# Expert weights loaded over dead tensors, conv taps in two parts, one more scatter unit ahead: a one-core adaLN block on Trainium2

## The chip, the cores and the metric

The kernel runs on one core of a Trainium2 chip. The metric is device microseconds of one execution; a time of a kernel is the median of its runs. The engines are called as the profile calls them: PE (TensorE, the matmuls), DVE (VectorE), ACT (ScalarE), POOL (GpSimd) and SP (SyncE, which here only issues DMAs). Each works through its own instructions in order and waits on semaphores for the others.

## The reference

One block on x of 4 batches, 1024 tokens and 128 features: layer norm and modulation, a mixer (second layer norm, projection to 2 x 256, causal depthwise convolution with 4 taps, a linear scan with a state of 16, gate, projection back), and then a mixture of 16 experts, in which each expert picks its 32 best tokens of each batch.

```python
h = _layernorm(x) * (1 + ca) + sa
# mixer on h
xn = _layernorm(h, ln_gamma, ln_beta)
x_part, z = split(einsum('bld,ed->ble', xn, W_in))
x_conv = silu(causal_depthwise_conv(x_part, conv_w, conv_b))      # 4 taps
state = state @ A.T + u_t @ Bm.T                                  # u_t = x_part at step t
out = (xc_t + state @ Cm) * sigmoid(z_t)
x = x + ga * (h + out @ W_out.T)
# experts
h = _layernorm(x) * (1 + cb) + sb
probs = softmax((silu(h @ router_w1) @ router_w2).transpose(0, 2, 1))
weights, idx = top_k(probs, 32)                                   # per batch and expert
val = (silu(h[idx] @ w1) * (h[idx] @ w2)) @ w3                    # per expert
x = x + gb * scatter_add(idx, val * normalised weights)
```

## The kernel before

The tokens of a batch lie as 128 chunks (partitions) of 8 steps. All work is fp32 in SBUF; only the one-hot scatter at the end uses bf16, each value being split into three parts (`parts`). The five engines have one program each, written out by hand in order.

**First stretch (about 10 to 70 us).** Per batch: DVE takes moments, POOL makes `rstd` and `neg_shift` (`power`) and modulates (`modulated`), ACT normalises (`first_norm` to `xhat`, `second_norm` to `xn`), PE transposes `xn`, ACT copies it to `xn_t`, and PE projects it in 512-column pieces into four PSUM banks. ACT empties each piece of the x half twice: L634 copies it to `u`, L637 writes the last tap, `conv_w * x + conv_b`, to `conv`. `u` has room for 3 steps of halo in front of its 8 steps; L636 copies the last three steps, shifted by one chunk, into that halo. DVE then adds the other three taps (`conv_tap`, L1175), each one instruction over 1024 elements: tap s reads `u` s steps back, and the halo gives what came from the chunk before. A tap waits on a semaphore for the tap before it. `u` exists once for all batches (two halves m), so ACT writes batch b's half when batch b-1's taps of that half are done. The scan's products (`scan_product`) run on PE during batch 3, with DVE copies and batch 3's taps between them.

**Output stretch (about 87 to 122 us).** Eight units (batch, half): PE applies the states (`states_out`, with `c_block` and `y1`) and projects (`project`, with `wout_g`); DVE gates, adds and takes moments; ACT normalises, modulates and applies the router's silu. SP stores the normalised rows to `norm_rows` and x1 to `sum_rows` in DRAM.

**Selection (about 127 to 143 us).** DVE picks the 32 best per expert and half batch in rounds of eight; PE and ACT merge halves and make weights.

**Experts and scatter (from 143 us).** POOL gathers the chosen rows by 16 indirect DMAs (`gather`, four per group of four experts). PE transposes a group (`pick_transposes`), ACT modulates it (`chosen_norm`), PE multiplies by w1 and w2 (L1096), ACT and DVE gate, PE multiplies by w3. Group 0 goes out by `row_out`, and POOL adds its rows to `sum_rows` by four indirect DMAs with accumulation (`add_rows`), each after the landing of the one before. Groups 1 to 3 go through `expert_out`; DVE weights them (`expert_value`) and ACT and POOL take turns to split them into three parts (`part`, `remainder`; `lo_ready` counts finished groups). PE scatters them with one-hot matrices (`scatter`, 12 matmuls per unit and group). The order of the scatters is a hand-written loop: the first EARLY = 3 units of group 1 between two experts, and after the last expert the first AHEAD = 6 units group by group, then the remaining units with all their groups. DVE adds the result to rows read back from `sum_rows` (`sum_read`), and SP stores the output.

**Expert weights.** SP loads three pieces of 128 KB per expert into `experts`, which has 8 slots. Experts 0 to 7 load at the start. Expert 8 + i waits until expert i's first product is done (`ffn_mm`) for w1 and w2, and until its group is through w3 (`row_out_mm`, `eout_mm`) for w3. SP's program then waits for `summed`, reads `sum_rows` back and stores.

## Time and profile before

| what | value |
|---|---|
| timed runs, median of 3 | 205.55 us (204.18 to 205.83) |
| profiled execution, its own time | 203.25 us |
| its span, first to last instruction | 201.5 us |
| mean granted TensorE clock | 0.89 of 2.4 GHz |
| busy: PE, DVE, ACT, POOL | 158.1, 141.4, 119.9, 106.3 us |
| bytes moved by DMA | 19.49 MB, mean 97 GB/s |

A busy share over the whole span says little here, as each stretch has its own limit. The chain of work that ended last is read backwards from the last instruction; a timeline row has start, duration, engine, line and, in brackets, how long the engine stood idle before it and what ended that. Rows of one line in a row are merged, with their count.

### The profile page before, as it was taken

What the parts mean: (1) busy time and instruction counts of PE and PEld (TensorE: products, weight loads), DVE (VectorE), ACT (ScalarE), POOL (GpSimd) and SP (SyncE); (2) the same over time, 40 slices, a digit from 0 to 9 for tenths busy, and PEclk for the clock granted to TensorE, in tenths of its full rate; (3) what the DMA queues carried; (4) which work ended last, traced back from release to release, by engine and by line L of the source; (5) the groups of instructions that cost most, each with busy time, mean ns of one, the idle gap of its engine ahead of it and who ended that gap; (6) DMA issues with size and microseconds to landing.
All of it is one profiled execution on the core that took longest, in us unless ns stands there. A gap on an engine that the chain in (4) does not pass through costs nothing.

```text
span 201.5 us, 3851 instructions
## 1 busy us (share of the span) xinstructions
PE 158.1 (78%) x1302; PEld 114.2 (57%) x1302; DVE 141.4 (70%) x414; ACT 119.9 (60%) x275; POOL 106.3 (53%) x110
## 2 busy tenths in 40 slices
PE   0667599499589899979999997630385899899794
PEld 0443363344154476559997684200345899789794
DVE  3599949979989649894599996869588255242083
ACT  2277889989998994371558998812432352553200
POOL 5584999926923000194779996000477774563400
PEclk9996579759999999985699999995559699999999
DMA  5969910000000000000114323500015359615746
GB/s 160 341 199 257 259 59 0 0 3 0 0 0 0 0 5 2 0 5 0 67 57 174 121 104 125 192 0 0 13 52 159 92 138 256 169 19 166 255 172 250
DMA packets 15075, 19.49 MB, mean 97 GB/s; under 512 B 2512, under 2 KB 9936, under 8 KB 15056
## 3 DMA queue, kind: packets, MB, share of 16 engines
q1 hardware_dynamic: 13968, 17.94, 27.3%
q0 software_dynamic: 1088, 1.31, 3.2%
q8 instruction: 10, 0.16, 0.4%
q14 instruction: 9, 0.07, 0.1%
HBM read 12.69 MB, written 6.55 MB: 96 GB/s over the span
## 4 chain that ended last, share of the span: by engine, by line
PE 52%; ACT 20%; issue 12%; POOL 7%; DMA 5%; DVE 3%; SPq 1%; POOLq 0%; DVEq 0%; ACTq 0%
PE bank L979 10%; PE bank L1077 8%; PE bank L1096 6%; PE bank L869 6%; ACT xn L539 6%; ACT xhat L539 5%; PE bank L965 4%; POOL gate_z L496 4%; PE bank L1061 3%; ACT conv L637 3%; DMA y<-in_w_mod 2%; PE bank L897 2%; DMA gate_z<-norm_rows,slot_row 2%; PE bank L884 2%; PE bank L951 2%
## 5 line engine op out<-in xcount | busy, mean ns | idle before, releaser
L1175 DVE SCALAR_TENSOR_TENSOR conv<-u,vec,conv 128x1024 f32<-128x1024 f32 x24 | 38.2, 1600 | 5.4 <-ACT conv L637 4.9
L412 POOL TENSOR_TENSOR rstd<-var,minus_half 128x8 f32<-128x8 f32 (+1 forms) x16 | 21.3, 1331 | 20.8 <-DVE var L1160 14.0
L496 POOL DMA_INDIRECT gate_z<-norm_rows,slot_row x16 | 16.8, 1049 | 22.5 <-DVE slot_row L1367 17.9
L979 PE MATMUL bank<-wout_g,y 128*128 128x128 f32 x128 | 19.7, 318 | 0.4 <-DVE y L1291 0.4
L869 PE MATMUL bank<-xn_t,win_t 128*128 128x512 f32 x32 | 19.0, 708 | 1.0 <-ACT xn_t L564 1.0
L979 PEld LDWEIGHTS bank<-wout_g,y 128*128 128x128 f32 x128 | 18.2, 226 | 2.0 <-DVE y L1291 0.7
L539 ACT ACTIVATE xhat<-hs,neg_shift,rstd 128x128 f32<-128x128 f32 x28 | 11.5, 482 | 10.7 <-POOL neg_shift L414 10.7
L1077 PE MATMUL bank<-gate_z,conv 128*128 128x128 bf16 x288 | 16.6, 219 | 1.6 <-issue 1.6
L1096 PE MATMUL bank<-gate_z,experts 128*128 128x128 f32 x128 | 17.0, 287 | 0.9 <-issue 0.9
L1077 PEld LDWEIGHTS bank<-gate_z,conv 128*128 128x128 bf16 x288 | 16.1, 98 | 2.1 <-issue 2.1
L1096 PEld LDWEIGHTS bank<-gate_z,experts 128*128 128x128 f32 x128 | 15.8, 201 | 1.8 <-issue 1.8
L897 PE MATMUL bank<-xn_t,win_t 128*128 128x512 f32 x32 | 16.2, 617 | 0.0
L855 PE MATMUL bank<-ident,xn 128*128 128x128 f32 x32 | 7.0, 358 | 8.0 <-ACT xn L539 8.0
L463 POOL IOTA xn_t<- 128x1024 f32 x1 | 1.0, 1038 | 22.9 <-PE bank L897 22.9
L440 POOL TENSOR_TENSOR hs<-xhat,scale_a 128x512 f32<-128x512 f32 x7 | 11.5, 1644 | 2.5 <-ACT xhat L539 2.4
L539 ACT ACTIVATE xn<-hs,neg_shift,rstd 128x128 f32<-128x128 f32 x32 | 12.7, 488 | 0.0
L442 POOL TENSOR_TENSOR hs<-hs,shift_a 128x512 f32<-128x512 f32 x7 | 12.4, 1765 | 0.5
L637 ACT ACTIVATE conv<-bank,vec 128x512 f32<-128x512 f32 x16 | 12.4, 772 | 0.0
L539 ACT ACTIVATE xhat<-xs,neg_shift,rstd 128x128 f32<-128x128 f32 x28 | 11.4, 494 | 0.8 <-POOL neg_shift L414 0.8
L634 ACT ACTIVATE u<-bank 128x512 f32<-128x512 f32 x16 | 9.4, 587 | 4.3 <-PE bank L869 4.3
L649 ACT ACTIVATE gate_z<-bank 128x512 f32<-128x512 f32 x16 | 9.2, 586 | 4.6 <-PE bank L897 4.6
L749 ACT ACTIVATE gate_z<-bank 128x256 f32<-128x256 f32 x16 | 6.0, 382 | 9.8 <-PE bank L1096 9.8
(209 smaller groups left out, 357.9 us busy)
## 6 DMA issues: line engine op xcount, KB each, us to landing
experts<-in_w SPq DMA_DIRECT2D x48, 128.0 KB, 3.0
norm_rows<-xhat SPq DMA_DIRECT2D x8, 256.0 KB, 2.1
sum_rows<-hs SPq DMA_DIRECT2D x8, 256.0 KB, 2.2
hs<-sum_rows SPq DMA_DIRECT2D x8, 256.0 KB, 5.1
out<-hs SPq DMA_DIRECT2D x7, 256.0 KB, 2.1
xs<-in_x SPq DMA_DIRECT2D x3, 512.0 KB, 6.8
xs<-in_x SPq DMA_DIRECT2D x2, 256.0 KB, 3.4
y<-in_w_mod SPq DMA_DIRECT2D x1, 384.0 KB, 4.6
```

The source lines that it names most:

```text
L412: ins = pool.tensor_tensor(r, var[:, kind, b, j0:j0 + n], minus_half[:, 0:n], ALU.pow)
L440: order.after(pool.tensor_tensor(hs[:, b, tiles], xhat[:, tiles, :], per_row(scale_a, b, HALF), ALU.mult))
L442: pool.tensor_tensor(hs[:, b, tiles], hs[:, b, tiles], per_row(shift_a, b, HALF), ALU.add).then_inc(h_ready, 1)
L496: pool.indirect_dma_start(out=picked[:, t // B, t % B, :], out_offset=None, in_=norm_rows, in_offset=bass.IndirectOffsetOnAxis(ap=slot_row ...
L539: ins = act.activation(dst(j), src(j), ACT.Identity, scale=rstd[:, kind, b, j0 + j:j0 + j + 1], bias=neg_shift[:, kind, b, j0 + j:j0 + j + 1])
L637: act.activation(conv[:, m, b, hf * W:(hf + 1) * W], src[:, :], ACT.Identity, scale=conv_w[:, CONV_TAPS * (m + 1) - 1:CONV_TAPS * (m + 1)] ...
L869: pe.matmul(take_bank(n)[:, :], win_t[:, m * P:(m + 1) * P], xn_t[:, b % 2, hf * HALF:(hf + 1) * HALF, :], start=True, stop=True).then_inc ...
L897: pe.matmul(take_bank(n)[:, :], win_t[:, INNER + m * P:INNER + (m + 1) * P], xn_t[:, b % 2, hf * HALF:(hf + 1) * HALF, :], start=True, sto ...
L979: ins = pe.matmul(out_bank[k1 % 2][:, k * D:(k + 1) * D], y_pair[:, k1 % 2, k // 2, m, (k % 2) * CH:(k % 2 + 1) * CH], wout_g[:, b, m, :], ...
L1077: ins = pe.matmul(dest[:, k * D:(k + 1) * D], onehot[:, g, b, j * CH:(j + 1) * CH], parts[:, g, i, b, :], start=(g == DG and k == tiles[0] ...
L1096: ins = pe.matmul(ffn_bank[e % FFN_BUFS][:, (half * FH + f) * P:(half * FH + f + 1) * P], experts[:, s, at:at + P], picked_t[:, g % 2, q], ...
L1175: dve.scalar_tensor_tensor(out=acc, in0=u[:, m, HALO - s:HALO - s + STEPS, :], scalar=conv_w[:, CONV_TAPS * (m + 1) - 1 - s:CONV_TAPS * (m ...
```

## The change

**Taps in two parts.** `u` loses its halo, and with it go ACT's L636 and a small memset on POOL. A tap is two instructions on DVE: one for the s steps that look into the chunk before (127 chunks), one for the other 8 - s steps.

**Weights.** `u`, `shift_a` and `scale_a`, `c_block`, `wout_g`, and `y1` and `carry1` become views of five larger tensors (`over_*`), and experts 8 to 15 are loaded over them, each into a place of its own: 8 to 11 when the last `xn` and the last tap are done, 12 to 15 after the last projection and SP's stores of rows.

**Order.** AHEAD is 7; `second_norm(0)` stands ahead of the `into_pad` copy on ACT.

```diff
-            def load_expert_in(e):
-                if e >= SLOTS:
-                    sp.wait_ge(ffn_mm, e - SLOTS + 1)
...
-            def load_expert_out(e):
-                if e >= SLOTS and e % G == 0:
-                    if g < DG:
-                        sp.wait_ge(row_out_mm, G * (g + 1))
-                    else:
-                        sp.wait_ge(eout_mm, g - DG + 1)
...
+            def load_expert(e):
+                sp.dma_start(weights[e][:, 0:DFF], w1[e]).then_inc(in_expert[e], 16)
+                sp.dma_start(weights[e][:, DFF:2 * DFF], w2[e]).then_inc(in_expert[e], 16)
+                sp.dma_start(weights[e][:, 2 * DFF:].rearrange("p (f d) -> p f d", f=FH), w3[e]).then_inc(
+                    in_expert_out[e], 16)
             for e in range(SLOTS):
+                load_expert(e)
+            sp.wait_ge(xn_ready, 2 * B)
+            sp.wait_ge(conv_done, 2 * B)
+            for e in range(SLOTS, SLOTS + 4):
+                load_expert(e)
...
+            sp.wait_ge(out_mm, UNITS)
+            for e in range(SLOTS + 4, E):
+                load_expert(e)
             sp.wait_ge(summed, 16 * DE)
...
-            pool.memset(u[:, :, 0:HALO, 0:1], 0.0).then_inc(const_ready, 1)
...
+            second_norm(0)
             act.wait_ge(pow_mm, 5)
             act.activation(into_pad[:, PAD:], small_bank[:, 0:P], ACT.Copy).then_inc(pow_ready, 1)
-
-            second_norm(0)
...
-                        act.activation(u[:, m, HALO + hf * HALF:HALO + (hf + 1) * HALF, :], tiles, ACT.Copy)
-                        if hf == 1:
-                            act.activation(u[:, m, 0:HALO, 1:], tiles[:, HALF - HALO:, 0:CH - 1], ACT.Copy)
+                        act.activation(u[:, m, hf * HALF:(hf + 1) * HALF, :], tiles, ACT.Copy)
...
-            EARLY, AHEAD = 3, 6
+            EARLY, AHEAD = 3, 7
...
-                dve.scalar_tensor_tensor(out=acc, in0=u[:, m, HALO - s:HALO - s + STEPS, :],
-                                         scalar=conv_w[:, CONV_TAPS * (m + 1) - 1 - s:CONV_TAPS * (m + 1) - s],
-                                         in1=acc, op0=ALU.mult, op1=ALU.add
-                                         ).then_inc(tap_done if s < CONV_TAPS - 1 else conv_done, 1)
+                tap = conv_w[:, CONV_TAPS * (m + 1) - 1 - s:CONV_TAPS * (m + 1) - s]
+                same, chunk_on = (acc[:, s:, :], u[:, m, 0:STEPS - s, :]), (acc[:, 0:s, 1:], u[:, m, STEPS - s:, 0:CH - 1])
+                for out, seen in (chunk_on, same):
+                    ins = dve.scalar_tensor_tensor(out=out, in0=seen, scalar=tap, in1=out, op0=ALU.mult, op1=ALU.add)
+                ins.then_inc(tap_done if s < CONV_TAPS - 1 else conv_done, 1)
```

The rest of the diff gives the views and `weights[e]` their places, one semaphore to each expert, and lowers the counts of `const_ready` by the memset that is gone.

On ACT, where it empties batch 0's x half, the rows before are these (`xhat` is the first norm of a later batch, L564 the copy of the transposed batch):

```order
L617 ACTIVATE into_pad<-bank 128x128
L539 ACTIVATE xn<-hs,neg_shift,rstd 128x128 x8
L564 ACTIVATE xn_t<-bank,vec 128x512 x2
L634 ACTIVATE u<-bank 128x512
L637 ACTIVATE conv<-bank,vec 128x512
L634 ACTIVATE u<-bank 128x512
L636 ACTIVATE u<-bank 128x3x127
L637 ACTIVATE conv<-bank,vec 128x512
L539 ACTIVATE xhat<-xs,neg_shift,rstd 128x128 x4
```

In the change the same place reads:

```order
L611 ACTIVATE bin_w<-bank 16x128
L535 ACTIVATE xn<-hs,neg_shift,rstd 128x128 x8
L614 ACTIVATE into_pad<-bank 128x128
L560 ACTIVATE xn_t<-bank,vec 128x512 x2
L627 ACTIVATE over_u<-bank 128x512
L628 ACTIVATE conv<-bank,vec 128x512
L627 ACTIVATE over_u<-bank 128x512
L628 ACTIVATE conv<-bank,vec 128x512
L535 ACTIVATE xhat<-xs,neg_shift,rstd 128x128 x4
```

The copy of three steps by 127 chunks is gone (it stood once per half m and batch), and `into_pad` has moved behind `xn`.

On DVE, the taps of one batch before, between the moments of two batches:

```order
L1159 TENSOR_SCALAR neg_mean<-mean_var 128x8
L1160 TENSOR_SCALAR var<-mean_var 128x8
L1175 SCALAR_TENSOR_TENSOR conv<-u,vec,conv 128x1024 x6
L1152 BN_STATS st<-hs 128x6 x8
L1157 BN_AGGR mean_var<-st 128x2 x8
```

And in the change, the three taps of one half (the other half's follow in the same form):

```order
L1148 TENSOR_SCALAR var<-mean_var 128x8
L1166 SCALAR_TENSOR_TENSOR conv<-over_u,vec,conv 128x127
L1166 SCALAR_TENSOR_TENSOR conv<-over_u,vec,conv 128x896
L1166 SCALAR_TENSOR_TENSOR conv<-over_u,vec,conv 128x2x127
L1166 SCALAR_TENSOR_TENSOR conv<-over_u,vec,conv 128x768
L1166 SCALAR_TENSOR_TENSOR conv<-over_u,vec,conv 128x3x127
L1166 SCALAR_TENSOR_TENSOR conv<-over_u,vec,conv 128x640
```

Six rows of 1024 elements have become twelve, whose elements sum up to almost the same.

On SP, before, from the last stores of rows to the reads back (in brackets the semaphores waited for):

```order
L351 DMA norm_rows<-xhat 128x512 [waits last_norm_ready]
L355 DMA sum_rows<-hs 128x512 [waits x1_ready]
L355 DMA sum_rows<-hs 128x512
L332 DMA experts<-in_w 128x256 [waits ffn_mm]
L333 DMA experts<-in_w 128x256
...
L343 DMA experts<-in_w 128x256 [waits row_out_mm]
L343 DMA experts<-in_w 128x256 x3
...
L343 DMA experts<-in_w 128x256 [waits eout_mm]
...
L380 DMA hs<-sum_rows 128x512 [waits summed]
```

And in the change, from the loads behind the taps on:

```order
L337 DMA over_u<-in_w 128x256 [waits conv_done,xn_ready]
L338 DMA over_u<-in_w 128x256
L339 DMA over_u<-in_w 128x256
...
L350 DMA norm_rows<-xhat 128x512 [waits last_norm_ready]
L354 DMA sum_rows<-hs 128x512 [waits x1_ready]
L354 DMA sum_rows<-hs 128x512
L337 DMA over_c<-in_w 128x256 [waits out_mm]
L338 DMA over_c<-in_w 128x256
L339 DMA over_c<-in_w 128x256
...
L377 DMA hs<-sum_rows 128x512 [waits summed]
```

All 24 loads now stand ahead of the selection, and nothing stands between the stores of rows and the reads back that waits for an expert.

## Rows read from the trace of the kernel before

**Rows 1.** Page, part 4: chain that ended last, shares by engine.

```profile
PE 52%; ACT 20%; issue 12%; POOL 7%; DMA 5%; DVE 3%; SPq 1%; POOLq 0%; DVEq 0%; ACTq 0%
```

**Rows 2.** Timeline, ACT, first stretch: start us, us, line, operation, [idle before].

```profile
20.81 3.19 ACT L539 ACTIVATE xn<-hs,neg_shift,rstd 128x128 f32<-128x128 f32 x8
...
32.73 0.52 ACT L636 ACTIVATE u<-bank 128x381 f32<-128x381 f32 x1
33.10 0.82 ACT L637 ACTIVATE conv<-bank,vec 128x512 f32<-128x512 f32 x1
...
65.02 3.17 ACT L539 ACTIVATE xn<-hs,neg_shift,rstd 128x128 f32<-128x128 f32 x8
```

**Rows 3.** Timeline, PE: the gathers' transposes, same columns.

```profile
150.20 0.33 PE L1030 MATMUL bank<-ident,gate_z 128*128 128x128 f32 x1 [0.59 <-DMA gate_z<-norm_rows,slot_row]
...
156.90 1.09 PE L1022 MATMUL bank<-ident,gate_z 128*128 128x128 f32 x4 [2.86 <-DMA gate_z<-norm_rows,slot_row]
...
163.05 0.60 PE L1022 MATMUL bank<-ident,gate_z 128*128 128x128 f32 x4
```

**Rows 4.** Timeline, PE: scatters of the first units, and at the end.

```profile
179.07 2.17 PE L1077 MATMUL bank<-gate_z,conv 128*128 128x128 bf16 x36 [0.47 <-issue]
...
190.44 8.20 PE L1077 MATMUL bank<-gate_z,conv 128*128 128x128 bf16 x144 [1.18 <-issue]
```

**Rows 5.** Waits, ACT: who waited for whom: us in total, times, longest.

```profile
ACT u L634 <- PE bank L869: 4.3, 6, 1.7
```

**Rows 6.** Timeline, POOL, first stretch: neg_shift of batches 0 and 3.

```profile
20.57 0.20 POOL L414 TENSOR_TENSOR neg_shift<-neg_mean,rstd 128x8 f32<-128x8 f32 x1
...
61.46 0.71 POOL L414 TENSOR_TENSOR neg_shift<-neg_mean,rstd 128x8 f32<-128x8 f32 x1
```

**Rows 7.** Timeline, DVE, first stretch and scan.

```profile
45.67 4.83 DVE L1175 SCALAR_TENSOR_TENSOR conv<-u,vec,conv 128x1024 f32<-128x1024 f32 x3 [1.79 <-ACT conv L637]
...
78.84 1.29 DVE L1242 SCALAR_TENSOR_TENSOR wout_g<-wout_t,gates 128x128 f32<-128x128 f32 x6
```

**Rows 8.** Line L1175, batch 1: count, ns min/median/max, first and last start.

```profile
L1175 DVE SCALAR_TENSOR_TENSOR conv<-u,vec,conv x6: 1286/2176/2293, 45.7 to 55.0; 128x1024 f32<-128x1024 f32 x6
```

**Rows 9.** Timeline, POOL: gathers 3, 7 and 11.

```profile
147.67 0.98 POOL L496 DMA_INDIRECT gate_z<-norm_rows,slot_row  x1 [0.31 <-issue]
...
152.96 1.32 POOL L496 DMA_INDIRECT gate_z<-norm_rows,slot_row  x1 [0.31 <-issue]
...
158.77 0.94 POOL L496 DMA_INDIRECT gate_z<-norm_rows,slot_row  x1 [0.30 <-issue]
```

**Rows 10.** Timeline, SP: first late load; reads back.

```profile
152.29 0.34 SPq L332 DMA_DIRECT2D experts<-in_w  x1
...
182.41 3.68 SPq L380 DMA_DIRECT2D hs<-sum_rows  x8
```

**Rows 11.** Stretches: length, busy us by engine, granted clock, DMA share, GB/s.

```profile
154.10:156.90 2.80, 0.00 (x0) 0.00 (x0) 1.06 (x3) 0.37 (x1) 2.19 (x3) 1.00 0.84 259
...
157.00:160.30 3.30, 3.30 (x16) 3.30 (x17) 1.35 (x3) 1.50 (x4) 2.38 (x4) 0.50 0.17 49
...
198.00:199.00 1.00, 0.64 (x12) 0.47 (x9) 0.42 (x2) 0.00 (x0) 0.00 (x0) 1.00 1.02 375
```

**Rows 12.** Timeline, PE, first stretch: first transposes of batches 1 and 2.

```profile
37.50 1.11 PE L855 MATMUL bank<-ident,xn 128*128 128x128 f32 x4 [2.40 <-ACT xn L539]
...
53.91 0.66 PE L855 MATMUL bank<-ident,xn 128*128 128x128 f32 x4 [1.66 <-ACT xn L539]
```

**Rows 13.** Page, part 2: granted clock, tenths, 40 slices of 5.04 us.

```profile
PEclk9996579759999999985699999995559699999999
```

**Rows 14.** Timeline, POOL: second, third and fourth row addition.

```profile
167.28 1.62 POOL L507 DMA_INDIRECT sum_rows<-conv,sum_row  x1 [0.30 <-issue]
173.63 1.58 POOL L507 DMA_INDIRECT sum_rows<-conv,sum_row  x1 [4.74 <-DMA sum_rows<-conv,sum_row]
...
178.46 1.57 POOL L507 DMA_INDIRECT sum_rows<-conv,sum_row  x1 [0.15 <-issue]
```

More of the change, by code:

```diff
@@ L109, in adaln_block @@
         row_weight = sb("row_weight", [P, DE])
-        experts = sb("experts", [P, SLOTS, 2 * DFF + FH * D])
+        SIZE = 2 * DFF + FH * D
+        experts = sb("experts", [P, SLOTS, SIZE])
+        over_u = sb("over_u", [P, 3 * SIZE])
+        over_mod = sb("over_mod", [P, 2 * B * D])
+        over_c = sb("over_c", [P, STEPS * INNER])
+        over_w = sb("over_w", [P, B * M * D])
+        over_state = sb("over_state", [P, 2 * B * CH])
         cond_s = sb("cond_s", [P, B])
-        shift_a = sb("shift_a", [P, B, D])
-        scale_a = sb("scale_a", [P, B, D])
+        c_block = over_c[:, :].rearrange("p (j i) -> p j i", j=STEPS)
+        shift_a = over_mod[:, 0:B * D].rearrange("p (b d) -> p b d", b=B)
+        scale_a = over_mod[:, B * D:].rearrange("p (b d) -> p b d", b=B)
         gates = sb("gates", [P, B, 2 * D])
         mod_b = sb("mod_b", [P, 2, B])
-        wout_g = sb("wout_g", [P, B, M, D])
+        wout_g = over_w[:, :].rearrange("p (b m d) -> p b m d", b=B, m=M)
         powers = sb("powers", [S, 3, (STEPS + 1) * S])
@@ L221, in adaln_block @@
         in_c, in_r1, in_r2 = sem("in_c"), sem("in_r1"), sem("in_r2")
-        in_expert = [sem(f"in_expert{i}") for i in range(SLOTS)]
-        in_expert_out = [sem(f"in_expert_out{i}") for i in range(SLOTS)]
+        in_expert = [sem(f"in_expert{i}") for i in range(E)]
+        in_expert_out = [sem(f"in_expert_out{i}") for i in range(E)]
         const_ready = sem("const_ready")
@@ L287, in adaln_block @@
         last_banks = (scatter_bank[UNITS - 1], scatter_bank[0])
+        LATE = E - SLOTS
+        weights = [experts[:, e] for e in range(SLOTS)] + [over_u[:, i * SIZE:(i + 1) * SIZE] for i in range(3)] + [
+            over_mod[:, 0:SIZE], over_c[:, 0:SIZE], over_c[:, SIZE:2 * SIZE], over_w[:, 0:SIZE], over_state[:, 0:SIZE]]
         row_out_bank = (bank[4], bank[5], bank[6], bank[7])
@@ L371, in _ @@
             keep_x1(B - 1, 1)
-            for g in range(SLOTS // G, NG):
-                for e in range(G * g, G * (g + 1)):
-                    load_expert_in(e)
-                for e in range(G * g, G * (g + 1)):
-                    load_expert_out(e)
+            sp.wait_ge(out_mm, UNITS)
+            for e in range(SLOTS + 4, E):
+                load_expert(e)
             sp.wait_ge(summed, 16 * DE)
@@ L995, in _ @@
             logits().then_inc(logits_mm, 1)
-            pe.wait_ge(const_ready, 14)
+            pe.wait_ge(const_ready, 13)
             pe.wait_ge(found_ready, 1)
@@ L1042, in row_out @@
                     ins = pe.matmul(row_out_bank[e % G][:, 0:D], hidden[(e // G) % 2][:, e % G, f, :],
-                                    experts[:, s, 2 * DFF + f * D:2 * DFF + (f + 1) * D],
+                                    weights[e][:, 2 * DFF + f * D:2 * DFF + (f + 1) * D],
                                     start=(f == 0), stop=(f == FH - 1))
@@ L1058, in expert_out @@
                         for q in range(G):
-                            s = (g * G + q) % SLOTS
-                            w3_s = experts[:, s, 2 * DFF + f * D:2 * DFF + (f + 1) * D]
+                            w3_s = weights[g * G + q][:, 2 * DFF + f * D:2 * DFF + (f + 1) * D]
                             ins = pe.matmul(eout_bank[32 * q:32 * q + 32, b * D:(b + 1) * D],
@@ L1081, in scatter @@
                 return ins
[L1083 removed]
+            EARLY, AHEAD = 3, 7
             first_transposes()
             for e in range(E):
[L1086 to L1087 removed]
+                g, q = e // G, e % G
+                pe.wait_ge(in_expert[e], 32)
                 pe.wait_ge(pickt_ready, g + 1)
@@ L1096, in _ @@
                         ins = pe.matmul(ffn_bank[e % FFN_BUFS][:, (half * FH + f) * P:(half * FH + f + 1) * P],
-                                        experts[:, s, at:at + P], picked_t[:, g % 2, q], start=True,
+                                        weights[e][:, at:at + P], picked_t[:, g % 2, q], start=True,
                                         stop=True)
```

35 lines of the change are left out of this document (9 added, 26 removed).

## The prediction

> **What bounds the kernel now.** I read the chain of work that ended last first. TensorE (PE) has 52% of it and ScalarE (ACT) 20% [rows 1]; the rest is the selection on VectorE (DVE), DMAs and waits. Followed in order of time, the chain is ACT's from about 20 to 69 us, PE's through the scan and the output stretch to 122 us, DVE's selection to 143 us, and PE's again from the first gathers to the end. A saving counts only where its engine carries the chain. So I read ACT's timeline in the first stretch, PE's in the last, and for each wait on them what was late behind it.
>
> In the first stretch the reader should see that ACT goes from copy to copy with hardly a gap [rows 2]. In the last, PE stands still three times: 2.86 us until gather 7 has landed [rows 3], 0.47 us and 1.18 us until a part of the weighted rows is there [rows 4].
>
> **Part 1: the halo copies on ACT (L636) go.** There are eight, two per batch. Where one stands between two others, the next instruction starts 0.37 us after it (32.73 to 33.10) [rows 2]; its own duration of 0.52 overlaps its successor. The two of batch 3 come when PE already carries the chain, and one of batch 2 comes just ahead of a wait of ACT for PE. Five are left: 5 x 0.37 = 1.85 us. ACT waited 4.3 us in all, in six places, for PE's projections in front of L634 [rows 5], so a copy taken away in batch 1 partly becomes a longer wait for PE. If both of batch 1 did so, 3 x 0.37 = 1.1 would be left. I take **1.5 us**, the middle, with 1.1 and 1.85 as ends. PE's projections and the scan follow ACT's xn, so they move up with it.
>
> **Part 2: second_norm(0) ahead of the into_pad copy.** The chain runs from bin_w over a matmul to into_pad and then to xn at 20.81, as if xn waited for it. But POOL's neg_shift, the third rstd that second_norm(0) waits for, ends at 20.57 + 0.20 = 20.77 [rows 2, 6]. ACT can't start before that in either order: **0**. into_pad then runs while PE transposes xn, and its reader is a projection later. The memset of u on POOL goes too; POOL is waiting for ACT then: 0.
>
> **Part 3: 24 taps become 48 instructions on DVE.** The number of elements is about the same, so the price is the start of 24 more instructions. The nearest row is six products of 128 elements in 1.29 us, 0.28 each [rows 7]: one per (1.29 - 0.28)/5 = 0.20 us, of which some 0.13 are the elements at the pitch of a whole tap (1.286 us for 1024) [rows 8]. That leaves 0.07 us per extra instruction, 24 x 0.07 = 1.7 us on DVE in all, but not on the path. What waits for the taps is POOL's last rstd: DVE does batch 1's taps, then batch 3's moments, then POOL ends at 61.46 + 0.71 = 62.17, and ACT takes it at 65.02 [rows 2, 6]: 2.85 us of cover. ACT will come 1.5 earlier. DVE stood idle for 1.79 us before batch 1's taps [rows 7], which six taps may use up first. With 0.37 that the taps start earlier, the rstd is ready at 62.17 - 0.37 - 1.79 + 12x = 60.0 + 12x at the worst (x is the extra per tap) and is wanted at about 63.5. So the split is hidden up to x = 0.29 us, four times what I take. In the scan the taps lie between copies that wait for PE; single ones move by less than 0.2 us. I put **0**. The price isn't bounded by the quiet row alone: in batches 0 and 1 most taps run beside POOL, and batch 1's have a median of 2.18 us against 1.29 for the fastest [rows 8]. If each part paid that difference anew, x would be 0.89; that end is a rival below.
>
> The Trainium skill says it more sharply (VectorE: DVE Perf Modes, section on the TRN2 errata with a fixed extra latency per instruction): many small tiles pay a fixed cost each, and it gives (N + 151)/0.96 ns for an fp32 add of two tensors. An estimate from that page is 151/0.96 = 157 ns per split, 3.8 us on DVE in all. The pitch of 0.20 us for 128 elements speaks for less than half of it when instructions follow without a wait.
>
> **Part 4: the last eight experts' loads leave the last stretch.** Twelve now go out once the last tap is done, twelve after the last projection, when SP has issued its stores of rows; each is 128 KB. The gathers start only when the selection is over, so SP and the DMA engines have room in both places. Only the norm and x1 stores are queued behind the first twelve on SP, and their data come later. Cost 0. What the loads did where they were:
>
> (a) The gathers. Gather 3 started at 147.67 and PE had it at 150.20, 2.53 us later. Gather 7 started at 152.96 and PE had it at 156.90, 3.94 later [rows 3, 9]. In between SP began to issue expert loads, at 152.29 [rows 10], and from 154.1 to 156.9 the DMA engines were busy for 0.84 of the time at 259 GB/s [rows 11]. Without them gather 7 lands at 155.5: PE starts **1.4 us** earlier.
>
> (b) The clock. After those 2.86 us of idle time PE ran at a granted 0.50 (1.2 GHz), 3.3 us of work from 157.0 to 160.3 [rows 11]. The new idle time is 2.86 - 1.4 = 1.46 us. In the first stretch there are two samples: after 2.40 us of idle time four transposes took 1.11 us, after 1.66 us the same four took 0.66 [rows 12], and the granted clock of these slices is 7 and 5 tenths in the first place, 9 in the second [rows 13]. 1.46 is on the side that kept 2.4 GHz. Then the 3.3 us become 1.65. But then the next gathers are late: gather 11 started at 158.77; with gathers 7 and 8 as short as the others it starts some 0.7 earlier and lands 2.53 later, at 160.6. PE took up its transpose at 163.05 [rows 3, 9]. So (a) and (b) together give 163.05 - 160.6 = **2.4 us**, and 0.6 of what they could give (3.05) is waited for.
>
> (c) The chain of parts. POOL's second row addition started at 167.28, and the third, which waits for its landing, at 173.63, 6.35 us later; a quiet one, 178.46 to SP's read at 182.41, took 3.95 [rows 10, 14]. POOL does the first subtraction right behind that third addition, and from there ACT, POOL and DVE take turns to the last part at 190.44. So that chain comes 6.35 - 3.95 = 2.4 earlier, plus 0.7 from the faster gathers: about 3.1. The wait of **0.47** goes.
>
> **Part 5: AHEAD 6 to 7.** Unit 6's scatters of two groups, 24 matmuls of 8.20/144 = 0.057 us [rows 4], 1.37 us, move in front of the wait for the last part. It would reach its end at 190.44 - 1.18 - 2.4 - 0.47 + 1.37 = 187.8; the part is there at 190.44 - 3.1 = 187.3. So **1.18** goes too. Less than 0.5 separates the two: if the additions gain a microsecond less, half of one comes back. Seven stores now follow each other where six did; the DMA engines were full then, share 1.02 at 375 GB/s [rows 11]. I put 0.1 against it (at most 0.5).
>
> **Sum.** 1.5 + 2.4 + 0.47 + 1.18 - 0.1 = 5.45 us. The profiled execution took 203.25 (span 201.5 and 1.75 around it) and would take 197.8. The three timed runs are 0.9 to 2.6 above it, median 205.55; I give the time in their terms: 205.55 - 5.45 = **200.1**.
>
> **The rivals.**
> - *The clock falls all the same.* For it: 1.46 us were never tried here, and the stretch ahead has gaps of PE's own. Against: the sample at 1.66. Then (a) gives 1.4 and (b) nothing, 1.0 less: 201.1. Chance 0.24.
> - *The loads weren't the cause.* Gather and additions stay as late as they were, the part still comes at 190.44. Part 5 alone then saves its 1.18, with the front 2.7: 202.9. For it: six loads and one gather are a small sample. Against: the DMA share in [rows 11]. Chance 0.12.
> - *DVE binds the first stretch.* Between x = 0.29 and 0.42 the 1.5 of ACT are eaten up (60.0 + 12 x 0.42 = 65.0). For it: the taps beside POOL already vary by 1 us. Then about 201.6. Chance 0.10.
> - *Slower.* The same place, with the contention beside POOL paid by each part: x = 0.89, rstd at 60.0 + 10.7 = 70.7, 5.7 later than ACT took it before. With the 3.95 of the last stretch that is 205.55 + 5.7 - 3.95 = 207.3. It decides from x = 0.75 on (65.02 + 3.95 = 69.0). Against: contention should go with elements, not with instructions. Chance 0.04.
>
> The case that I forecast has 0.50.
>
> **How the numbers follow.** About 1% (2 us) is what a measurement of this kernel can tell from no change, so faster means under 203.5. Forecast, clock and DVE cases lie under it (0.84), and I count a third of the second rival, which is only 0.6 under it: faster 0.88, same 0.08, slower 0.04. The low end: 1.85 in front and 3.05 + 0.47 + 1.18 behind give 199.0, less 0.7 for the spread of the runs: 198.3. The high end: DVE and clock case together (3.0 us left) give 202.6; with a little for the chain of parts 202.8. The second rival's 202.9 and the slower one are left out, 0.16 in all.
>
> **What will show it.** ACT should reach the last second_norm 1.5 us earlier, with no wait for POOL there; a tap's two parts together should take at most 0.1 us more than one did. The first transposes of group 1 should start some 1.5 us after PE's last matmul before them, at a granted clock of 1.0, and group 2's should wait a little for gather 11. The third addition should follow the second by about 4 us, and PE should scatter without a gap to the end. I am wrong if the granted clock falls there, if a gather or an addition is still late with no load beside it, or if ACT stands waiting for POOL's rstd.

## The result, and the profile after

| | median us | mean of all runs (count) | ratio to the kernel before |
|---|---|---|---|
| kernel before, over all comparisons | 204.3 to 205.3 | 204.8 | |
| changed kernel, first runs | 197.8 (197.5 to 201.3) | 198.6 (4) | 0.964 [0.959, 0.969] |
| again, beside the first experiments | 199.94 | 199.3 (6) | 0.962 [0.953, 0.971] |
| again, beside the last experiments | 199.54 | 199.6 (6) | 0.974 [0.969, 0.980] |

The changed kernel is faster by about 3%. The recorded 197.8 lies 0.5 below the predicted range (198.3 to 202.8). Executions of one kernel differ here by up to 6.7 us (`taps_only`, 200.5 to 207.2), and in the profiles TensorE's granted clock falls in other places in each; a ratio leaves the slowest ones out, so means over all runs stand beside it. The mean of the 16 runs of the changed kernel is 199.3, which is 5.5 below 204.8; the forecast gain was 5.45. The profile of the changed kernel shown here is of the execution that took 201.28, the longest of its first four.

The chain that ended last in the changed kernel (beside [rows 1]), and the granted clock over 40 slices of the changed kernel (beside [rows 13]):

```profile
PEclk9995869859969999995599999997558999999999
...
PE 51%; ACT 15%; issue 12%; POOL 8%; DVE 7%; DMA 6%; SPq 1%; POOLq 0%; DVEq 0%
```

ACT's share fell from 20% to 15%, and the slice with a 6 at 156 to 161 us before is a 9 now. At 90 to 100 us, at the start of the output stretch, stand two slices of 5, where before 8, 5 and 6 stood.

**The last stretch did about what was forecast.** Timeline of PE and then of POOL in the changed kernel, beside [rows 3, 9, 14]. Its first gather starts 1.16 later in this execution (144.79 against 143.63), so times are compared from there.

```profile
157.16 0.66 PE L1013 MATMUL bank<-ident,gate_z 128*128 128x128 f32 x4 [1.78 <-DMA gate_z<-norm_rows,slot_row]
...
162.96 0.66 PE L1013 MATMUL bank<-ident,gate_z 128*128 128x128 f32 x4 [1.04 <-DMA gate_z<-norm_rows,slot_row]
...
182.41 14.24 PE L1065 MATMUL bank<-gate_z,conv 128*128 128x128 bf16 x252
```

```profile
154.13 1.32 POOL L492 DMA_INDIRECT gate_z<-norm_rows,slot_row  x1 [0.30 <-issue]
155.76 1.39 POOL L492 DMA_INDIRECT gate_z<-norm_rows,slot_row  x1 [0.30 <-issue]
...
168.37 1.62 POOL L503 DMA_INDIRECT sum_rows<-conv,sum_row  x1 [0.30 <-issue]
172.61 1.58 POOL L503 DMA_INDIRECT sum_rows<-conv,sum_row  x1 [2.62 <-DMA sum_rows<-conv,sum_row]
```

After 1.78 us of idle time the four transposes take 0.66, not 1.09: the clock stayed at 2.4 GHz. The windows beside [rows 11] say the same (granted 1.00), and show the DMA engines at 0.17 of their time instead of 0.84:

```profile
154.00:157.00 3.00, 1.38 (x13) 1.19 (x11) 2.33 (x5) 0.79 (x3) 2.56 (x2) 1.00 0.17 44
157.10:160.00 2.90, 2.84 (x25) 2.83 (x26) 1.70 (x5) 1.78 (x5) 2.05 (x3) 1.00 0.18 45
```

The third addition follows the second by 4.24 us (6.35 before), and the last 252 scatters run without a gap: both waits of [rows 4] are gone. Gather 7 still took 1.32 us to issue and gather 8 1.39, though no load runs beside them.

**Ahead of the gathers the forecast is not seen.** ACT, DVE and PE of the changed kernel, as in [rows 2, 7]:

```profile
20.80 3.19 ACT L535 ACTIVATE xn<-hs,neg_shift,rstd 128x128 f32<-128x128 f32 x8 [1.17 <-POOL neg_shift L411]
23.89 0.26 ACT L614 ACTIVATE into_pad<-bank 128x128 f32<-128x128 f32 x1
...
65.66 3.17 ACT L535 ACTIVATE xn<-hs,neg_shift,rstd 128x128 f32<-128x128 f32 x8
```

```profile
87.34 2.51 DVE L1166 SCALAR_TENSOR_TENSOR conv<-over_u,vec,conv 128x381 f32<-128x381 f32 x2
89.78 2.47 DVE L1280 SCALAR_TENSOR_TENSOR y<-gate_z,bank 128x512 f32<-128x512 f32 x4
```

```profile
87.68 2.04 PE L956 MATMUL bank<-over_state,over_c 32*128 32x128 f32 x32 [0.98 <-ACT bank L571]
91.11 3.78 PE L970 MATMUL bank<-over_w,y 128*128 128x128 f32 x16 [1.38 <-DVE y L1280]
94.82 2.08 PE L956 MATMUL bank<-over_state,over_c 32*128 32x128 f32 x16
96.83 3.44 PE L970 MATMUL bank<-over_w,y 128*128 128x128 f32 x16
100.19 1.16 PE L956 MATMUL bank<-over_state,over_c 32*128 32x128 f32 x16
```

The first `xn` starts straight behind POOL's `neg_shift`, at the same time as before (20.80 and 20.81). The last `second_norm` starts at 65.66, where the forecast had it 1.5 us ahead of 65.02: this pair of profiles shows no saving in the first stretch.

And the very last tap (batch 3, m = 1, s = 3) takes 2.51 us in two parts (1.37 before); the first `y` waits for it, and PE waits 1.38 us for `y` (0.44 before). PE's products behind that wait run at half clock (3.78 and 2.08 for what takes 2.05 and 1.16 later), but so they did before, and the wait is not what brought the clock down. The same product before, and the window of the changed kernel in which the clock falls (PE's columns, then those of the weight loads, DVE, ACT and POOL, the granted clock, DMA):

```profile
89.63 3.78 PE L979 MATMUL bank<-wout_g,y 128*128 128x128 f32 x16 [0.44 <-DVE y L1291]
```

```profile
89.00:90.00 1.00, 0.73 (x14) 0.49 (x10) 1.00 (x2) 0.00 (x0) 0.92 (x2) 0.76 0.07 16
```

A mean of 0.76 says that the clock went from 1.0 to 0.5 at about 89.5; PE's state products ran until 89.72, and only then did the wait begin.

### The profile page after: what moved, and what is told of

The parts are those of the page before. It is cut to its first block, busy times and chain, and to the rows that moved or that the text cites. A ratio compares the mean times of both kernels' runs of the same rounds, so it can differ in the third digit from the quotient of the medians.

```text
span 199.5 us, 3863 instructions
## 1 busy us (share of the span) xinstructions
PE 159.1 (80%) x1302; PEld 113.9 (57%) x1302; DVE 145.2 (73%) x438; ACT 117.6 (59%) x267; POOL 102.9 (52%) x109
## 4 chain that ended last, share of the span: by engine, by line
PE 51%; ACT 15%; issue 12%; POOL 8%; DVE 7%; DMA 6%; SPq 1%; POOLq 0%; DVEq 0%
PE bank L970 9%; PE bank L1065 8%; PE bank L860 8%; POOL gate_z L492 6%; ACT xn L535 6%; PE bank L1084 5%; PE bank L956 5%; PE bank L875 3%; DMA xs<-in_x 3%; PE bank L1049 3%; ACT xhat L535 2%; PE bank L888 2%; PE bank L942 2%; ACT conv L628 2%; DVE st L1140 2%
## 5 line engine op out<-in xcount | busy, mean ns | idle before, releaser
L1166 DVE SCALAR_TENSOR_TENSOR conv<-over_u,vec,conv 128x127 f32<-128x127 f32 (+5 forms) x48 | 42.5, 929 | 3.8 <-ACT conv L628 3.4
L860 PE MATMUL bank<-xn_t,win_t 128*128 128x512 f32 x32 | 20.7, 765 | 0.8 <-ACT xn_t L560 0.7
L970 PE MATMUL bank<-over_w,y 128*128 128x128 f32 x128 | 19.4, 314 | 1.4 <-DVE y L1280 1.4
L970 PEld LDWEIGHTS bank<-over_w,y 128*128 128x128 f32 x128 | 18.0, 224 | 2.9 <-DVE y L1280 1.6
L888 PE MATMUL bank<-xn_t,win_t 128*128 128x512 f32 x32 | 16.0, 614 | 0.0
L627 ACT ACTIVATE over_u<-bank 128x512 f32<-128x512 f32 x16 | 9.4, 590 | 7.4 <-PE bank L860 7.4
L436 POOL TENSOR_TENSOR hs<-xhat,over_mod 128x512 f32<-128x512 f32 x7 | 11.8, 1691 | 1.8 <-ACT xhat L535 1.8
L628 ACT ACTIVATE conv<-bank,vec 128x512 f32<-128x512 f32 x16 | 12.3, 770 | 0.0
L846 PE MATMUL bank<-ident,xn 128*128 128x128 f32 x32 | 5.9, 319 | 6.9 <-ACT xn L535 6.9
L956 PEld LDWEIGHTS bank<-over_state,over_c 32*128 32x128 f32 x128 | 8.5, 203 | 4.6 <-ACT bank L571 2.3
L445 POOL TENSOR_TENSOR hs<-hs,xs 128x512 f32<-128x512 f32 x8 | 10.6, 1329 | 0.6
L956 PE MATMUL bank<-over_state,over_c 32*128 32x128 f32 x128 | 9.9, 302 | 1.0 <-ACT bank L571 1.0
```

The source lines that it names most:

```text
L436: order.after(pool.tensor_tensor(hs[:, b, tiles], xhat[:, tiles, :], per_row(scale_a, b, HALF), ALU.mult))
L445: pool.tensor_tensor(hs[:, b, tiles], hs[:, b, tiles], xs[:, b, tiles], ALU.add).then_inc(base_ready, 1)
L628: act.activation(conv[:, m, b, hf * W:(hf + 1) * W], src[:, :], ACT.Identity, scale=conv_w[:, CONV_TAPS * (m + 1) - 1:CONV_TAPS * (m + 1)] ...
L860: pe.matmul(take_bank(n)[:, :], win_t[:, m * P:(m + 1) * P], xn_t[:, b % 2, hf * HALF:(hf + 1) * HALF, :], start=True, stop=True).then_inc ...
L888: pe.matmul(take_bank(n)[:, :], win_t[:, INNER + m * P:INNER + (m + 1) * P], xn_t[:, b % 2, hf * HALF:(hf + 1) * HALF, :], start=True, sto ...
L956: ins = pe.matmul(sc_bank[q][:, m * QC + k * CH:m * QC + (k + 1) * CH], c_block[rows, 2 * q + k, m * P:(m + 1) * P], y1[rows, b, :], start ...
```

## The experiments

**Each half of the change alone, and both kernels again.** `loads_only` has the new places and times of the weights and nothing else of the change; `taps_only` has the split taps and nothing else. `b_again` is the kernel before, `a_again` the changed kernel. The edits are shown against the changed kernel. In `loads_only`, with AHEAD 6 and `second_norm(0)` behind `into_pad`:

```diff
+                        if hf == 1:
+                            act.activation(u[:, m, 0:HALO, 1:], tiles[:, HALF - HALO:, 0:CH - 1], ACT.Copy)
...
+                dve.scalar_tensor_tensor(out=acc, in0=u[:, m, HALO - s:HALO - s + STEPS, :],
```

In `taps_only`, with the same two and the old loads:

```diff
-        weights = [experts[:, e] for e in range(SLOTS)] + [over_u[:, i * SIZE:(i + 1) * SIZE] for i in range(3)] + [
...
+        weights = [experts[:, e % SLOTS] for e in range(E)]
```

> The kernel before, unchanged, for a second profile. Theory A: the 2.3 us by which the timed runs lie above the profiled execution are lost in the first stretch, where PE's granted clock falls to 1.2 GHz and rises again; then this profile, if its time is nearer 205, shows more microseconds at 0.5 ahead of 70 us and the first state product (L965, 87.01 in the first profile) up to 2.3 us later, with the stretch from the first gather to the end unchanged at 57.9 us (143.6 to 201.5). Rival B: the difference lies around the span or in the last stretch; then L965 stands at 87.0 again. The ratio to itself is 1.00.

> The changed kernel, unchanged, for a second profile. Its first profile had a time of 201.3 and reached the first state product at 87.7, later than the kernel before, while three timed runs took 197.5 to 197.8. Theory A (the first stretch depends on where PE's clock falls): a profile of about 197.7 reaches the first state product some 3.5 us earlier, at 84 to 85, and its stretch from the first gather to the end is the same 54.7 us as in the first profile. Rival B (the last stretch differs): 87 to 88 again, and less than 52 us from the first gather on. Time 197.7, ratio 0.964.

> The kernel before with the loads moved alone: experts 8 to 15 over the dead tensors, at the two early places; taps in one part with halo copies, AHEAD 6, into_pad ahead of second_norm(0). Theory (the loads held up a gather and the row additions): the changed kernel's first profile had its last part 2.2 us earlier after the first gather than before; that ends PE's wait, so 2.2 us faster, ratio 0.989, range 1.5 to 2.9 us. Rival (not the loads): gather 7 is taken up 3.9 us after its start as before, the third addition follows the second by 6.3 us, no change in time.

> The kernel before with the taps alone: u without halo, no halo copies on ACT, taps in two parts; loads, AHEAD and the place of second_norm(0) as before. Theory (ACT carries the chain there): 1.5 us faster, 1.1 to 1.85, ratio 0.993. Rival 1 (DVE binds the stretch, or POOL holds up the second parts): within 0.5 us of before. Rival 2 (the clock of PE follows from where ACT leaves gaps): more than 2.3 us faster, ratio under 0.989, with fewer microseconds at 0.5 ahead of 70 us.

Measured: kernel before 204.86; `b_again` 204.33, ratio 0.998 [0.995, 1.002]; `a_again` 199.94; `loads_only` 201.67, 0.984 [0.980, 0.989]; `taps_only` 205.12, no gain. So the loads are worth 3.2 us (2.2, at most 2.9, had been expected) and the split taps by themselves nothing, where 1.5 was forecast for the copies. Where an execution loses its time is mostly the first stretch: in `b_again` the first state product came at 90.9 us instead of 87.0, while the stretch from the first gather to the end took 58.0 us, as before (57.8). For `a_again` 197.7 had been expected; that was missed. `b_again` also showed what my one profile of before had hidden. ACT, POOL and PE of `b_again`:

```profile
21.93 0.28 ACT L617 ACTIVATE into_pad<-bank 128x128 f32<-128x128 f32 x1 [1.84 <-PE bank L803]
22.10 3.17 ACT L539 ACTIVATE xn<-hs,neg_shift,rstd 128x128 f32<-128x128 f32 x8
```

```profile
19.28 0.20 POOL L414 TENSOR_TENSOR neg_shift<-neg_mean,rstd 128x8 f32<-128x8 f32 x1
```

```profile
17.39 3.78 PE L768 MATMUL bank<-win_t,ident 128*128 128x512 f32 x4
21.10 0.79 PE L803 MATMUL bank<-powers,bin_w 16*128 16x128 f32 x2
```

POOL was ready at 19.48, and `xn` started at 22.10: PE's warm-up products took 3.78 us here (2.93 in the first profile), so `into_pad` came late and `xn` stood behind it for 2.6 us.

**The order, and the last tap.** `order_only` is the kernel before with `second_norm(0)` moved, `a_order0` the changed kernel with the old order, `a_halo` the changed kernel with halo copies and one-part taps, `a_taplater` has the last tap behind the first unit's `y`.

`order_only`, against the kernel before (`a_order0` is the reverse, in the changed kernel):

```diff
+            second_norm(0)
             act.wait_ge(pow_mm, 5)
             act.activation(into_pad[:, PAD:], small_bank[:, 0:P], ACT.Copy).then_inc(pow_ready, 1)
-            second_norm(0)
```

`a_taplater`, against the changed kernel:

```diff
-            conv_tap(B - 1, 1, 3)
             for n in range(UNITS + 1):
...
+                    if n == 0:
+                        conv_tap(B - 1, 1, 3)
```

> The kernel before with second_norm(0) ahead of the into_pad copy, and nothing else. The prediction puts this edit at 0: xn can't start before POOL's third rstd, level with into_pad in the first profile (20.77 and 20.81). The theory formed since: that was one execution. In the repeated run of before neg_shift was ready at 19.48 and xn started at 22.10, behind into_pad, since PE's warm-up products of L768 ran at the lower granted clock there; so the order pays what into_pad is later than POOL, 0 to 2.6 us, 1 to 2 in the median: 202.5 to 203.5 beside 204.6 for the kernel before, with xn at POOL's neg_shift in the trace. Rival: other work takes the gap up (PE's transposes wait, or into_pad's reader is late), or into_pad is rarely late: within 0.4 of the kernel before.

> The changed kernel with the old order of into_pad and second_norm(0). If the order is worth 1 to 2 us, this is 200.1 to 201.5 where the changed kernel has 199.1 (mean of ten runs), and xn starts behind into_pad, 1 us or more after POOL's neg_shift. If the order is worth nothing, as the prediction has it: 199 within 0.5.

> The changed kernel with the halo copies on ACT and the taps in one part; loads, order and AHEAD 7 as in the change. The prediction has parts 1 and 3 at 1.5 us together: 200.6. The theory formed since, from the run with the taps alone (205.12 beside 204.86): the copies' saving is given back at the last tap of batch 3, 2.51 us in two parts beside POOL's base(0) against 1.37 in one, and in the clock of the output stretch: 198.6 to 199.6, level with the changed kernel, with the first y on DVE 1.28 us after the first state product instead of 2.1 and xn of batch 3 about 1.3 later after xn of batch 0.

> The changed kernel with the last tap of batch 3 (m = 1, s = 3) moved on DVE behind the first unit's two y, where DVE stands idle for 2.68 us until the first projection. If that tap, 2.51 us beside POOL, is what holds the first y: y starts 0.2 to 0.4 us after the first state product's quarter is there instead of 2.1, and the whole comes 0.8 to 1.3 us earlier, 197.8 to 198.3. Rival: the first x1 addition is late by POOL's base(0) or by the tap in its new place, and the gain is less than 0.3.

Measured, beside 204.91 for the kernel before: `order_only` 203.59, 0.991 [0.986, 0.996]; `a_order0` 200.87, 0.983 [0.977, 0.990]; `a_halo` 199.77, 0.975 [0.969, 0.981]; `a_taplater` 197.9, 0.964 [0.956, 0.972]. In the means the order is worth 1.4 us put in alone (203.4 against 204.8) and 2.0 taken out (201.3 against 199.3). ACT's rows in `order_only` show how, although PE's L803 product was about as late as in `b_again` (20.92, there 21.10):

```profile
20.58 3.19 ACT L539 ACTIVATE xn<-hs,neg_shift,rstd 128x128 f32<-128x128 f32 x8 [1.17 <-POOL neg_shift L414]
23.67 0.25 ACT L618 ACTIVATE into_pad<-bank 128x128 f32<-128x128 f32 x1
```

The trace of `a_order0` does not show its loss: there, too, `xn` starts 0.03 us behind POOL's `neg_shift` (20.50), where 1 us or more had been expected; the 2.0 rests on the times alone.

`a_halo` is level with the changed kernel within 0.5 (means 199.7 and 199.3): in the whole change, too, the split brings next to nothing. `a_taplater` gained 1.1 in the mean of six runs that lie between 195.3 and 200.4, and not by the path that I had expected: its `y` starts 1.27 us after the first state product instead of 2.1, yet its eighth x1 addition comes only 0.7 earlier after that product (34.9 us against 35.6), as the tap now takes 3.51 us ahead of the second unit's `y`. It also drew a short first stretch. Its PE rows show that the clock falls without the wait for the first `y` too: that wait is down to 0.16 us, and the products run at half clock all the same.

```profile
84.75 2.46 PE L956 MATMUL bank<-over_state,over_c 32*128 32x128 f32 x32 [0.98 <-ACT bank L571]
87.36 3.78 PE L970 MATMUL bank<-over_w,y 128*128 128x128 f32 x16 [0.16 <-DVE y L1278]
```

**AHEAD, and the clock of the output stretch.** `a_ahead6` and `b_ahead7` change that one number. `a_warm` gives PE two products that nobody reads, in the two places where it waits at the start of the output stretch; `a_warm_taplater` has the later tap as well.

```diff
+                if n == 0:
+                    unread(tr_bank[0], W)
                 if n < UNITS:
                     states_out(n)
+                if n == 1:
+                    unread(tr_bank[0], W // 2)
```

> The changed kernel with AHEAD back at 6. The prediction puts AHEAD 7 at 1.18, less 0.1 for seven stores in a row. With the loads moved and AHEAD 6 the run of the loads alone had PE wait 0.99 us in front of its last 144 scatters. So 1.0 slower: about 200.1 where the changed kernel has 199.1 (mean of ten runs), with that wait of about 1 us in the trace. Rival: the output's stores set the end, and PE's gap is hidden by them: within 0.3.

> The kernel before with AHEAD 7 alone. Unit 6's 24 scatters, 1.37 us, fill the 1.18 us in front of the last part: 1.1 less, 203.8 beside 204.9, and no wait in front of the last scatters. Rival as with AHEAD 6 in the changed kernel: the stores take it back, within 0.3.

> The changed kernel with two products that nobody reads on TensorE, one of 512 columns in front of states_out(0), where TensorE waits 1.0 us for ACT, and one of 256 columns in front of project(0), where it waits 1.3 us for DVE. In the profiles with 10.2 us at a granted 0.50 at the start of the output stretch, its eight x1 additions end 35.1 to 35.5 us after the first state product; in the two with 3.4 us, 33.1. If the idle time there makes the clock fall, the stretch stays at 1.0 and the kernel gains 1.5 to 2 us: 197.1 to 197.6. Rival: the clock falls all the same, or the chain there is not TensorE's: within 0.4 of 199.1.

> The same two products together with the last tap of batch 3 behind the first unit's two y. The later tap alone measured 197.9 (mean 198.2). If both gains are on the path and add up: 196.0 to 196.7. If the clock falls all the same, 197.9 to 198.5. If the products now delay project(0), since DVE's y comes sooner, some 0.5 us more.

Measured, beside 205.08: `a_ahead6` 200.77, 0.974 [0.967, 0.980]; `b_ahead7` 204.41, 0.999 [0.994, 1.003], inconclusive by time. In the traces the wait is back in `a_ahead6` and gone in `b_ahead7`, and the time from the first gather to the end is 55.9 and 56.9 us, against 54.9 in the mean of nine profiles with AHEAD 7 and the new loads and 57.9 in five with neither: AHEAD is worth 1.0 in both pairs. The last scatters in `a_ahead6`:

```profile
189.12 8.20 PE L1065 MATMUL bank<-gate_z,conv 128*128 128x128 bf16 x144 [0.89 <-issue]
```

`a_warm` measured **195.64** (mean 196.1), 0.957 [0.951, 0.963], the fastest of all and 3.1 under the changed kernel's mean. PE and the granted clock in `a_warm`:

```profile
83.61 1.13 PE L759 MATMUL bank<-win_t,ident 128*128 128x512 f32 x2
84.67 2.00 PE L956 MATMUL bank<-over_state,over_c 32*128 32x128 f32 x32
86.60 0.70 PE L759 MATMUL bank<-win_t,ident 128*128 128x256 f32 x2
88.09 2.05 PE L970 MATMUL bank<-over_w,y 128*128 128x128 f32 x16 [0.80 <-DVE y L1284]
90.08 1.16 PE L956 MATMUL bank<-over_state,over_c 32*128 32x128 f32 x16
```

```profile
PEclk9995589759999999999999999995559999999999
```

The two slices of 5 at 90 to 100 us are gone, the first projection takes 2.05 instead of 3.78, and the eighth x1 addition starts 32.5 us after the first state product instead of 35.6. Which of the two products keeps the clock was not tried apart. With the later tap as well it is 199.14 (mean 198.7), where 196.0 to 196.7 had been expected: once PE is fast, the second unit's `y` behind that tap is what it waits for, 1.48 us, and the eighth x1 addition starts at 34.1. That is 1.6 of the 2.6 lost against `a_warm`; the rest is not explained.

**What the split is worth when the clock is kept.** `a_repeat` is the changed kernel. `a_warm_halo` and `b_warm` have the same two products, in the changed kernel with halo copies and in the kernel before.

> The changed kernel once more, beside the next two. If the mean of its ten runs so far stands for it: 199.0 within 0.8, and the four runs with 197.8 as their median were a low draw. If those four stand for it: 197.8 within 0.5.

> The changed kernel with the halo copies and one-part taps, and the two unread products that kept the clock up. From xn of batch 0 to xn of batch 3 the kernels with halo copies took 45.9 us in the mean of six profiles, the split ones 43.8 in eight. If the split's saving there is real and was given back by the clock of the output stretch alone, it shows in full once the clock is kept: some 2 us ahead of the scan less 0.5 to 0.8 for the earlier first y, so 197.3 to 197.8 here beside 196.1 for the split kernel with the same products (mean of six). Rival: the split is worth little whatever the clock does: within 0.5 of 196.1.

> The kernel before with the same two unread products. Its output stretch took 35.1 us with 10.2 us at a granted 0.50 and 33.1 with 3.4. If the products keep the clock here too, some 32.2: 1 to 2.9 less, so 202 to 203.5 beside 204.8, a smaller gain than the changed kernel's 2.9, which always had 10.2. Rival: the gap is 0.98 and 0.5 us here and the products cost as much as the clock: within 0.4 of 204.8.

Measured, beside 204.5: `a_repeat` 199.54 (198.7 to 200.7); `a_warm_halo` 196.9, mean 197.6, 0.957 [0.952, 0.963]; `b_warm` 203.14, mean 203.0, 0.980 [0.971, 0.989]. The means follow the expectations: with the products the split kernel is 1.5 ahead of the one with halo copies (196.1 against 197.6), without them 0.4. The medians and the overlapping intervals of these two would not decide it alone; the stages of the profiles point the same way, 2.5 less in the first stretch and 0.8 more in the output stretch.

All 17 profiles, cut at the same milestones, each the start of the instruction named (mean us, number of profiles; the two with the later tap are left out of the third and fourth line, `b_ahead7` of the last):

```
                                            one-part taps   split taps
xn of batch 0 to xn of batch 3                46.2 (8)       43.7 (9)
xn of batch 3 to the first state product      22.0 (8)       22.0 (9)
from there to the 8th x1 addition             34.1 (6)       35.6 (6)
   the same with the two unread products      31.7 (2)       32.5 (1)
8th x1 addition to the first gather           21.5 (8)       21.5 (9)
                                            old order        new order
first xn                                      21.4 (7)       20.4 (10)
                                            old loads, 6     new loads, 6    new loads, 7
first gather to the end                       57.9 (5)       55.7 (2)        54.9 (9)
```

The sum is -1.1 (order) -2.5 (first stretch) +1.5 (output stretch) -3.0 (loads and AHEAD) = -5.1, beside -5.5 in the means of the runs. Single profiles scatter: the first line runs from 44.2 to 47.8 with one-part taps and from 42.6 to 44.9 with split ones. By these stages the split is worth 1.0 net (2.5 less 1.5); by the times it is worth 0 (`taps_only`) to 0.4 (`a_halo`).

**Which path the loads act on.** Two kernels with the old loads, `order_only` and `b_warm`, happened to run their first expert products at half clock (4.1 and 4.2 us instead of 2.92), so that the late loads were issued 1.1 to 1.2 us later after the first gather. `order_only`, PE and POOL:

```profile
156.80 0.66 PE L1021 MATMUL bank<-ident,gate_z 128*128 128x128 f32 x4 [0.32 <-DMA gate_z<-norm_rows,slot_row]
```

```profile
174.75 1.58 POOL L507 DMA_INDIRECT sum_rows<-conv,sum_row  x1 [5.12 <-DMA sum_rows<-conv,sum_row]
```

In these two, PE takes up gather 7 12.1 and 12.3 us after the first gather, as early as with the new loads (13.3 before), and the clock stays up behind it. But the third addition still follows the second by 6.7 and 7.2 us, and the stretch from the first gather to the end takes 57.9 and 58.0, as in the kernel before. An earlier gather 7 and a kept clock bring nothing as long as the additions are late.

## Why the prediction was right or wrong

**The size.** The forecast took 5.45 off the median of three runs, 205.55. The gain is 5.5 in the means. The recorded 197.8 is 2.3 under the predicted 200.1: some 0.75 since the kernel before has a mean of 204.8, 0.05 from the gain, and 1.5 since the first four runs came out under the mean of all 16 (199.3). The step of the range that failed is its last, "less 0.7 for the spread of the runs": the changed kernel's executions run from 195.9 to 201.3. That the gain agrees with 5.45 is luck: by the stages above part 1 was 1.0 too small and part 2 1.1, part 3 was 1.5 too good, part 4 0.7 too large and part 5 0.1 to 0.3.

**Part 1 (1.5), mis-sized.** The first stretch lost 2.5 in the mean, above the end of 1.85. The traces show one reason: PE's wait ahead of the transposes of batch 2 is 1.28 in the changed kernel and 1.63 to 2.05 with the copies, and where the clock fell behind it, four projections (L869) took 3.78 us in `b_again` and 1.98 in the first profile. My profile of before was a short one there, 44.2 against a mean of 46.2.

**Part 2 (0), wrong.** The step "ACT can't start before that in either order" was read from an execution in which POOL and `into_pad` came level, 20.77 and 20.81. In others `xn` started up to 2.7 us after POOL was done. The order is worth 1.1 in the profiles, 1.4 to 2.0 in the times, against 0.

**Part 3 (0), wrong, and not at the place of the rivals.** The price in the moments' stretch stayed hidden: the last rstd was no wait, and six taps took 12.33 instead of 11.47 beside POOL and 8.52 instead of 7.76 without it, 0.13 to 0.14 per split. That is twice the 0.07 that I took; and by the row that I named, 1.286 us for 1024, the elements of a product of 128 are 0.16 and not 0.13, which would have left 0.04. The Trainium skill's fixed cost per instruction (VectorE: DVE Perf Modes, TRN2 errata) gives an estimate of 157 ns; the trace is nearer to that page than to my reading.

What failed is "single ones move by less than 0.2 us": the last tap took 1.14 more, and the first `y` came 2.1 us after the first state product instead of 1.27. With the clock kept by the two products that costs 0.8 (32.5 against 31.7). Without them the output stretch lost 1.5 in the mean, of which only a part is shown to be the tap's. The clock fell there in every profile without the products. Where it stayed down for some 10 us, kernels with one-part taps took 35.1 (three profiles) and split ones 35.6 (six); in the other three profiles with one-part taps it stayed down for 3.4 us, and they took 33.2. Why all six split ones had the long fall is not shown; the wait behind the last tap did not start it, as the changed kernel's window at 89 us and `a_taplater` show.

**Part 4 (2.87 with the wait of 0.47), right in its cause, mis-sized, and wrong in the weight of its steps.** The loads were the cause: 2.2 us in the last stretch, 3.2 in the times of `loads_only`; the 1 us between the two is not settled. Where they now run they cost nothing that shows, as forecast (35.1 us to the eighth x1 addition in `a_halo` and before). The sum counted (a) and (b), 2.4, as savings of their own; `order_only` and `b_warm` had both without a gain. They count only together with (c), the chain of additions and parts. Inside it (a) was 0.9, not 1.4 (12.37 us from the first gather to its transposes, 13.27 before), in part since gather 7's issue stayed as long without loads beside it; so group 2 came 1.25 earlier, not 2.4, and the last part 2.2 earlier, not 3.1. (b) held: the clock stayed up after 1.78 us of idle time.

**Part 5 (1.18 less 0.1), right:** 0.8 to 1.0.

**The rivals.** "The clock falls all the same" did not happen at gather 7; it happened at the start of the output stretch, before the change as after it, in a place that no step named. "DVE binds the first stretch" and "slower" are excluded by the moments' stretch, "the loads weren't the cause" by `loads_only`.

## What to carry to other kernels

Two instructions that come level in one profile are no proof of an order that costs nothing: profile the kernel before twice and take a stage's term from the stages of both. A saving ahead of TensorE counts only if TensorE does not then wait, so look for the instruction that will stand directly in front of its next product. Where TensorE's clock falls at the start of a long stretch of products, filling the waits there with products that nobody reads can be worth as much as the largest part of a change (3.1 us here, 1.8 in the kernel before). And when a wait and a half clock stand side by side, look which came first before one is called the cause of the other.

## What had not been expected of the hardware

Which of DVE and POOL pays when they meet depends on which instruction starts first. POOL's first product of `base(0)` and the last tap, in the kernel before:

```profile
86.94 2.23 POOL L448 TENSOR_TENSOR hs<-hs,gates 128x512 f32<-128x512 f32 x1
90.47 1.28 POOL L448 TENSOR_TENSOR hs<-hs,gates 128x512 f32<-128x512 f32 x1
```

```profile
86.67 1.37 DVE L1175 SCALAR_TENSOR_TENSOR conv<-u,vec,conv 128x1024 f32<-128x1024 f32 x1
```

The tap started first (86.67) and ran at its own speed, and POOL's product took 2.23 instead of 1.28. In the changed kernel POOL's product started at 87.61, while the first part (0.70 us from 87.34) still ran, took 1.56 and got in between the two; the second part, from 88.0, took 1.89 us, as the view of that line shows (ns min/median/max of the two parts):

```profile
L1166 DVE SCALAR_TENSOR_TENSOR conv<-over_u,vec,conv x2: 700/1294/1889, 87.3 to 88.0; 128x381 f32<-128x381 f32 x1, 128x640 f32<-128x640 f32 x1
```

So each part of a split instruction can lose its place anew. The Trainium skill (SBUF — State Buffer, section on the two separate sides) states it as a lock: whichever of the two starts first keeps the shared ports for its whole instruction, and the other one stands. These rows agree: POOL's product ends 1.13 us behind the end of the tap before the change, and 1.13 us behind the end of the tap's first part after it.

The issue of an indirect gather is longer beside DVE, too. Where no DVE instruction ran at its start it took 0.94 to 0.99 us in all 17 profiles (the first gather 1.18); some took up to 1.45, with and without loads beside them. Gather 8 of the changed kernel, 1.39 us from 155.76, began in the middle of this row of DVE:

```profile
155.59 0.74 DVE L1384 TENSOR_SCALAR conv<-xn_t,slot_at 128x1024 bf16<-128x1024 f32 x1
```

It ended at 156.33, the gather's issue at 157.15, 0.82 us later. The same holds for all 20 issues of gathers 8 to 10 that took over 1.3 us: each ended 0.81 to 0.82 us behind such a DVE instruction that ran when it began. Which gather is hit differs: 7 and 8 in 13 profiles, 8 alone in `order_only`, none in `b_warm`. No run moved these DVE instructions to test it.
